# Six layers of attention and feed-forward: two passes over 32 blocks per layer, or one sequence of 192 blocks

## The diff under test

The six layers become one sequence of `G` = 192 blocks, and block `g` of it is block `g % 32` of layer `g // 32`. The pipeline is filled once and drained once. The feed-forward of a block runs inside the attention steps of later blocks, spread over five of them: shift and centering 2 steps behind, variance 3, power and spread 4, up 5, down 6. It works on 128 columns at a time and in the parts of D23 that are free between the reads of K and the next use. Centering is one matmul with a constant matrix in place of a mean matmul and a subtraction. The power of the feed-forward's variance is a 33rd column of the attention's. The weights are held twice (`RB` and `X`, `W1S`, `W2S`, `FVS`), the residual `X` is kept in DRAM meanwhile, and the rotary tables are scaled a block at a time, in every step.

```diff
-                    pool.tensor_tensor(rn[:, st % 2, :], ss[:, :], mhalf[:, :], ALU.pow).then_inc(s["powed"], 1)
...
+                    if att:
+                        pool.wait_ge(s["ss_ready"], st + 3)
+                    if "pow" in ffn:
+                        pool.wait_ge(s["eps_f"], ffn["pow"] + 1)
...
+                    if st - 6 >= 0:
+                        pool.wait_ge(s["late3"], st - 3)
+                    pool.tensor_tensor(rn[:, st % 2, lo:hi], ss[:, st % 2, lo:hi], mhalf[:, lo:hi], ALU.pow).then_inc(s["powed"], 1)
...
+                pool.tensor_tensor(TS[g % 2], TAB[:, :, n % BB, :], QSB[l % 2], ALU.mult).then_inc(s["tabs_ready"], 1)
```

ScalarE, in the order of a step (between them stand its copies, Exp and squares of the attention, as before):

```diff
+                if "shift" in ffn:
+                    b = ffn["shift"]
+                    act.wait_ge(s["y_added"], b + 1)
...
+                    shifted(XSB, b).then_inc(s["shift_f"], 1)
+                if "down" in ffn and ffn["down"] + NB < G:
...
+                    shifted(blk_cols(XN, b % NB), b).then_inc(s["xs_ready"], 1)
...
+                if ffn and st <= G + 4:
+                    act.wait_ge(s["late3"], st - 1)
+                if "up" in ffn:
...
+                    m = gelu(b, 2)
+                if "shift" in ffn:
...
+                    act.activation(SQB, D23[:, CEN_AT:CEN_AT + P], ACT.Square)
+                    m = act.activation(CEN[b % 3], D23[:, CEN_AT:CEN_AT + P], ACT.Copy)
+                if ffn and st <= G + 4:
+                    m.then_inc(s["bank3_read"], 1)
+                if "up" in ffn:
+                    b = ffn["up"]
+                    act.wait_ge(s["up01"], b + 1)
+                    gelu(b, 0)
+                    gelu(b, 1).then_inc(s["gelu"], 1)
...
                         act.activation(PTb[:, x * CH:(x + 1) * CH], PB[6 + x], ACT.Copy).then_inc(s["pt_copied"], 1)
...
+                if "spread" in ffn:
...
+                    act.activation(XAB, XHB, ACT.Identity, scale=fv[:, 0:1], bias=fv[:, 1:2]).then_inc(s["affine"], 1)
```

VectorE, behind the residual add and behind the scores:

```diff
+                if "var" in ffn:
...
+                    dve.tensor_scalar(ss[:, (st + 1) % 2, 2 * HEADS:2 * HEADS + 1], D23[:, VAR_AT:VAR_AT + 1], EPS, None, ALU.add)\
+                       .then_inc(s["eps_f"], 1)
+                if "down" in ffn:
...
+                    dve.scalar_tensor_tensor(blk_cols(XL, b % NB), D23[:, DOWN_AT:DOWN_AT + P], FVS[(b // NB) % 2][:, 8:9],
+                                             blk_cols(XL, b % NB), ALU.add, ALU.add).then_inc(s["layer_out"], 1)
...
+                if ffn and st <= G + 4:
+                    dve.wait_ge(s["bank3_read"], st - 1)
+                if "up" in ffn:
+                    if ffn["up"] >= 1:
+                        dve.wait_ge(s["down"], ffn["up"])
+                    hidden(ffn["up"], 2)
+                if "spread" in ffn:
...
+                    dve.tensor_tensor(XHB, CEN[b % 3], D23[:, SPREAD_AT:SPREAD_AT + P], ALU.mult).then_inc(s["norm_f"], 1)
+                if "up" in ffn:
+                    dve.wait_ge(s["gelu"], ffn["up"] + 1)
+                    hidden(ffn["up"], 0)
+                    hidden(ffn["up"], 1)
```

TensorE:

```diff
+            def ffn_early(st):
...
+                if "down" in ffn:
...
+                    for f, (f0, fn) in enumerate(FT):
+                        m = pe.matmul(D23[:, DOWN_AT:DOWN_AT + P], w2[0:fn, f, :], HB3[0:fn, f, :], start=(f == 0), stop=(f == 2))
+                    m.then_inc(s["down"], 1)
+                if "var" in ffn:
+                    b = ffn["var"]
+                    pe.matmul(D23[:, VAR_AT:VAR_AT + 1], SQB, mean_w[:, 0:1], start=True, stop=True).then_inc(s["var_f"], 1)
...
+            def ffn_late(st):
+
+                ffn = ffn_of(st)
+                if ffn and st + 3 < G:
+                    pe.wait_ge(s["sqk"], st + 4)
+                    pe.wait_ge(s["rotk"], st + 4)
...
+                if "up" in ffn:
+                    pe.wait_ge(s["affine"], ffn["up"] + 1)
+                    m = up(ffn["up"], 2)
+                if "spread" in ffn:
+                    pe.wait_ge(s["powed"], st + 3)
+                    m = pe.transpose(D23[:, SPREAD_AT:SPREAD_AT + P], rn[:, st % 2, 2 * HEADS:2 * HEADS + 1].to_broadcast([P, P]),
+                                     ident)
+                if "shift" in ffn:
+                    pe.wait_ge(s["shift_f"], ffn["shift"] + 1)
+                    m = pe.matmul(D23[:, CEN_AT:CEN_AT + P], center_w, XSB, start=True, stop=True)
+                if ffn and st <= G + 4:
+                    m.then_inc(s["late3"], 1)
+                if "up" in ffn:
...
+                    up(ffn["up"], 0)
+                    up(ffn["up"], 1).then_inc(s["up01"], 1)
...
+            for st in range(-3, G + 7):
+                if 0 <= st < G:
+                    turn_qk(st)
+                if 0 <= st - 2 < G:
+                    project_out(st - 2)
+                ffn_early(st)
+                if st + 3 < G:
+                    project_qk(st)
+                if 0 <= st < G:
+                    scores(st)
+                    project_v(st)
+                ffn_late(st)
+                if 0 <= st - 1 < G:
+                    turn_p(st - 1)
+                    values(st - 1)
```

More of the change, by code:

```diff
@@ L27, in build_program @@
     NB = NC * NBLK
+    G = DEPTH * NB
     BB = SEQ // P
@@ L79, in build_program @@
         V3 = sb("V3", [P, 4, CH])
-        w1 = sb("w1", [P, 2 * FF])
-        w2 = sb("w2", [P, 3, D])
-        fvec = sb("fvec", [P, 9])
+        W1S = [sb(f"w1{x}", [P, 2 * FF]) for x in range(2)]
+        W2S = [sb(f"w2{x}", [P, 3, D]) for x in range(2)]
+        FVS = [sb(f"fvec{x}", [P, 9]) for x in range(2)]
         gl = sb("gl", [P, 2, CH])
@@ L102, in build_program @@
         VW = [V2, V3]
+        GLB = hh[:, 4, 0:384].rearrange("p (f n) -> p f n", f=3)
+        HB3 = hh[:, 5, 0:384].rearrange("p (f n) -> p f n", f=3)
+        XSB, XHB = hh[:, 4, 384:512], hh[:, 5, 384:512]
+        TS = [wA[:, 2 * x:2 * x + 2, :].rearrange("p a n -> p (a n)").rearrange("p (a d) -> p a d", d=DH) for x in range(2)]
         def chunk(buf, c):
@@ L128, in build_program @@
         o_inv = sb("o_inv", [P, 16])
-        QST = [r[:, :].bitcast(bf16) for r in (RA, RB)]
+        XR = RB
+        QST = [r[:, :].bitcast(bf16) for r in (RA, X)]
         KST = [TOK[:, :, :].rearrange("p a b -> p (a b)").bitcast(bf16), XC[:, :].bitcast(bf16)]
@@ L149, in build_program @@
         RK = [sb(f"RK{i}", [P, NC * NBLK, NE]) for i in range(2)]
+        XAB, SQB = [RK[0][:, :, :].rearrange("p a e -> p (a e)")[:, x * P:(x + 1) * P] for x in range(2)]
+        CEN = [r[:, :, :].rearrange("p a e -> p (a e)")[:, x * P:(x + 1) * P] for r, x in ((RK[1], 0), (RK[1], 1), (PR, 0))]
+        QSB = [r.rearrange("p (a d) -> p a d", d=DH) for r in
+               (mxp[:, :, :, :].rearrange("p h q k -> p (h q k)"), CM[:, :, :].rearrange("p a e -> p (a e)")[:, 0:4 * DH])]
         wsum = sb("wsum", [P, NC * NBLK])
@@ L297, in windows_in, with ffn_of @@
         def windows_in(g):
-            return 16 * sum(6 if n % BB else 4 for n in (x % NB for x in range(g % 2, g + 1, 2)))
+            return 16 * sum(6 if n % BB else 4 for n in range(g % 2, g + 1, 2))
         def slot_of(h, r):
             return h if r < 2 else 1 - h
-        K_LAYER = 3
-        K_ATT = K_LAYER + DEPTH
+        K_ATT = 3
         K_MOE = K_ATT + 1
         K_RMS = K_ATT + 2
[L309 to L321, removed]
+        def ffn_of(st):
+            return {stage: st - back for stage, back in
+                    (("shift", 2), ("var", 3), ("pow", 4), ("spread", 4), ("up", 5), ("down", 6)) if 0 <= st - back < G}
+        DOWN_AT, VAR_AT = CH, CH + P
+        SPREAD_AT, CEN_AT = CH + 2 * P, CH + 3 * P
+        UP_AT = [[0, 256, 512], [128, 384, 640]]
         @block.sync
@@ L357, in straddling_windows @@
                 sp.dma_start(v[96:128, 3, :], v[64:96, 1, :]).then_inc(arrived, 16)
[L359 to L366, removed]
+            layer_weights(0)
+            sp.wait_ge(s["x1_ready"], NC)
+            sp.dma_start(xkeep, X[:, :]).then_inc(s["x_stored"], 16)
+            for n in range(G):
+                if n % NB == 10 and n // NB + 1 < DEPTH:
+                    layer_weights(n // NB + 1)
+                elif n % NB == 10:
+                    sp.wait_ge(s["y_added"], (DEPTH - 1) * NB)
+                    sp.dma_start(XR[:, :], xkeep).then_inc(s["x_back"], 16)
+                straddling_windows(n)
             sp.dma_start(wC[:, :, :], t["wC"]).then_inc(s["w1att_in"], 16)
@@ L459, in att_pool, with scaled_tables @@
                     pool.tensor_tensor(M1K[st % 3], M1K[st % 3], M2[:, 1024:2048], ALU.add).then_inc(s["addk"], 1)
[L461 to L465, removed]
+                if st + 4 < G:
+                    scaled_tables(st + 4)
+            def scaled_tables(g):
+                l, n = divmod(g, NB)
+                if n == 0:
+                    pool.wait_ge(s["tables_in"], 16)
+                    pool.wait_ge(s[f"qsb_in{l % 2}"], 16 * (l // 2 + 1))
+                if g >= 2:
```

(149 more changed lines are left out.)

320 lines of the change are left out of this document (141 added, 179 removed).

## What the kernel has to compute

```python
for i in range(6):
    x = attn_layer(shift_tokens(x), Wqkv[i], q_scale[i], k_scale[i], Wo[i]) + x
    x = ffn_layer(shift_tokens(x), ln_g[i], ln_b[i], W1[i], b1[i], W2[i], b2[i]) + x

def shift_tokens(t):                     # second half of the features comes from the token before
    a, s = jnp.split(t, 2, -1)
    s = jnp.pad(s, ((0, 0), (1, 0), (0, 0)))[:, :-1]
    return jnp.concatenate([a, s], -1)

def attn_layer(x, Wqkv, qs, ksc, Wo):    # 16 heads of 64, windows of 32 that see themselves and the one before
    q, k, v = heads(x @ Wqkv)
    q, k = l2norm(q) * qs, l2norm(k) * ksc
    q, k = rotary(q, scale), rotary(k, 1 / scale)
    return local_attention(q, k, v) @ Wo

def ffn_layer(x, g, bln, W1, b1, W2, b2):
    mu = x.mean(-1, keepdims=True)
    var = ((x - mu) ** 2).mean(-1, keepdims=True)
    xn = (x - mu) / jnp.sqrt(var + 1e-05) * g + bln
    a, gate = jnp.split(xn @ W1 + b1, 2, -1)          # 2 x 341
    return a * jax.nn.gelu(gate, approximate=False) @ W2 + b2
```

## Where the time went without the edit

| | us |
|---|---|
| median of 3 runs | 5667.62 |
| lowest and highest run | 5661.05, 5679.34 |
| the profiled execution | 5660.95 |
| its span | 5659.2 |

### Its profile

The page is one execution under the profiler, slowest core; times in us unless marked ns, Lnnn a source line. Parts: engine busy times, 40 slices in busy tenths (PEclk is TensorE's granted clock), DMA queues, the critical chain, the costliest instruction groups (busy, mean ns, idle before and its releaser), DMA issues.

```text
span 5659.2 us, 159986 instructions
## 1 busy us (share of the span) xinstructions
PE 5125.1 (91%) x71200; PEld 3078.3 (54%) x71200; DVE 3870.2 (68%) x4279; ACT 2710.5 (48%) x3489; POOL 2765.6 (49%) x1297
## 2 busy tenths in 40 slices
PE   8899889998999889988999889986899999998999
PEld 5566646664666556664666456653222222256776
DVE  5988469974889389856898398943666666723333
ACT  1565436653566346643565355642355555541111
POOL 2888458863888278844887198831111111110000
PEclk8999899998999899989999899988799999979999
DMA  1111101111111111110111111102111011000000
GB/s 53 31 37 36 54 18 38 39 35 37 37 36 40 42 28 37 38 58 12 39 37 38 40 32 35 40 21 60 20 18 18 18 27 25 2 34 2 4 4 6
DMA packets 95344, 173.49 MB, mean 31 GB/s; under 512 B 24793, under 2 KB 36706, under 8 KB 93026
## 3 DMA queue, kind: packets, MB, share of 16 engines
q1 hardware_dynamic: 91810, 154.23, 9.7%
q10 hardware_dynamic: 2880, 9.44, 1.2%
HBM read 55.71 MB, written 8.39 MB: 11 GB/s over the span
## 4 chain that ended last, share of the span: by engine, by line
PE 76%; ACT 8%; DVE 6%; issue 4%; POOL 3%; SPq 1%; DMA 1%; ACTq 0%; DVEq 0%; POOLq 0%
PE D L1171 7%; PE D L1090 6%; PE D L1105 5%; PE D L1112 5%; PE D L1022 5%; PE D L1365 4%; PE D L1287 4%; PE D L1129 4%; PE D L1070 4%; PE D L1138 3%; PE D L1140 3%; PE D L1078 3%; ACT V L673 3%; PE D L1250 3%; PE D L1270 3%
## 5 line engine op out<-in xcount | busy, mean ns | idle before, releaser
L448 POOL TENSOR_TENSOR rn<-ss,mhalf 128x32 f32<-128x32 f32 x192 | 1212.2, 6313 | 312.5 <-DVE ss L787 310.4
L897 DVE TENSOR_REDUCE mxp<-D 128x2 f32<-128x1024 f32 (+3 forms) x640 | 672.2, 1064 | 309.5 <-PE D L1254 153.8
L673 ACT ACTIVATE V<-D 128x1024 f32<-128x1024 f32 (+3 forms) x426 | 365.9, 896 | 281.4 <-PE D L1270 280.3
L457 POOL TENSOR_TENSOR XC<-XC,TOK 128x1024 f32<-128x1024 f32 x132 | 311.7, 2361 | 334.8 <-DVE TOK L845 334.6
L845 DVE TENSOR_TENSOR TOK<-D,RA 128x1024 f32<-128x1024 f32 x384 | 466.3, 1214 | 0.0
L453 POOL TENSOR_TENSOR hh<-hh,rr 128x1024 f32<-128x1024 f32 x192 | 364.6, 1899 | 207.8 <-DVE rr L815 207.6
L1171 PE MATMUL D<-PTb,V 64*64 64x32 f32 x24576 | 417.6, 222 | 53.5 <-issue 34.9
L1171 PEld LDWEIGHTS D<-PTb,V 64*64 64x64 f32 x24576 | 398.7, 138 | 95.8 <-issue 95.4
L608 ACT ACTIVATE V<-D 128x512 f32<-128x512 f32 x384 | 229.3, 597 | 445.1 <-PE D L1138 379.9
L785 DVE TENSOR_REDUCE ss<-TOK 128x32 f32<-128x2048 f32 x192 | 436.9, 2276 | 1.1 <-POOL rn L448 1.1
L1105 PE MATMUL D<-RB,XN 128*128 128x512 f32 x768 | 373.2, 609 | 40.2 <-DVE TOK L845 39.3
(11 more groups left out here) (215 smaller groups left out, 10161.9 us busy)
## 6 DMA issues: line engine op xcount, KB each, us to landing
V<-V SPq DMA_DIRECT2D x936, 64.0 KB
V<-V SPq DMA_DIRECT2D x192, 192.0 KB
RA<-tabs_dram SPq DMA_DIRECT2D x6, 2048.0 KB, 7.7
RB<-watt_dram SPq DMA_DIRECT2D x6, 2048.0 KB, 12.1
parts_dram<-hh SPq DMA_DIRECT2D x48, 128.0 KB, 2.3
RA<-parts_dram SPq DMA_DIRECT2D x12, 384.0 KB
TOK<-parts_dram ACTq DMA_DIRECT2D x36, 128.0 KB
RB<-parts_dram SPq DMA_DIRECT2D x12, 384.0 KB
```

The lines of the kernel that those rows point to most:

```text
L448: pool.tensor_tensor(rn[:, st % 2, :], ss[:, :], mhalf[:, :], ALU.pow).then_inc(s["powed"], 1)
L673: act.activation(PTE[i % 3][:, 2 * hp:2 * hp + 2, 0:CH - r * P], pair_of(("S", i + LAG, hp))[:, :].rearrange("p (h n) -> p h n", h=2)[:, : ...
L897: dve.tensor_reduce(mxp[:, 2 * hp:2 * hp + 2, qt, kc], pair_of(("F", at, hp))[:, :].rearrange("p (h n) -> p h n", h=2)[:, :, 0:keys], AX.X ...
```

## Expected

TensorE was taken to bound the steps: floor 17.0 us plus 1.3 us of waits, 18.3 us; 192 x 18.3 + 90 = 3604 us against 3727, 123 less, 5545 us. Predicted 5540 us, range 5370 to 5700.

## On the chip

New time over old: 0.9771, so faster.

The changed kernel takes 5538.04 us (median of 4 runs, 5523.18 to 5554.29) against 5666.51 us of the kernel before (4 runs): ratio 0.9771, 95% interval 0.9748 to 0.9793. The profiled executions have spans of 5538.1 and 5659.2 us, so their difference, 121.1 us, can be followed in the traces.

What follows compares the result with a forecast made beforehand.

Steps and rivals of the forecast that it cites:

- What is removed: At the layers' ends: drain, feed-forward and refill take 236 us a layer, in a stack of some 3727 us.
- TensorE's floor: In each steady step: 14.53 us plus an estimated 2.5 us of feed-forward work on TensorE gives 17.0 us.
- The wait: Ahead of the value matmuls, behind ScalarE's Gelu table load, gelus, square and copy: about 18.3 us a step, 1.3 over 17.0.
- A second chain: Variance, GpSimd's power, normalization, values, next variance: some 17.4 us a step; at that step the kernel would take 5372 us.
- A lower clock: TensorE, less busy, gets a lower clock and both chains' waits add up: step 19.5 us, kernel 5775 us; slower had chance 0.17.
- the one filling and the one drain: At the sequence's two ends: one refill and one drain stay, about 80 us left, put at 90 us in the sum.

## Looking back

### Why the prediction was right, and what was off inside it

The main cause of the outcome: at the end of every layer the kernel before drained its pipeline, ran the feed-forward alone and filled the pipeline again. Five such ends took 822 us and now take 92, and the last feed-forward and its merge took 113 us and the end now takes 25, which frees 819 us. In return the steps, which now hold the feed-forward, are longer; that costs 695 us, a stop of 18 us included. The difference is the 121 us of the profiled runs (5659.2 to 5538.1 us), or the ratio 0.977. That an unslowed step is longer by the feed-forward alone (17.78 against 14.53 us) was shown by the changed kernel without it: its unslowed steps took 14.52 us, and the kernel 4879 us in its one execution. Some 55 of the 695 us, and a stop of 17 us, stayed there, in a mean step of 15.04 us against 14.74 before: that part comes with the merged sequence and not with the feed-forward's work.

Point by point:

- What is removed. The forecast took the six layers for some 3727 us, with 236 us of drain, feed-forward and refill in each. The records show 3737 us, from 133.3 to 3870.0, so this was right. The 236 us hold attention work as well: from one copy of the value sums to the next, across the end of a layer, it is 164.4 us, 150 more than a steady step.
- TensorE's floor. The forecast added 2.5 us of feed-forward matmuls to 14.53 and got 17.0 us. With the wait filled by 0.65 us of other matmuls the step was 17.7 us, almost without idle time, so 17.0 us of it are real work. This was right too.
- The wait. The forecast said that the value matmuls would wait for ScalarE, which loads Gelu's table and runs the feed-forward's small operations ahead of the copy of the turned weights. The trace shows just that, and the copies of the turned weights moved in front of two gelus shortened the step from 17.78 to 17.38 us and the kernel from 5538 to 5436 us. Its size was off, and this is the step that failed: 1.3 us over the floor were forecast and 0.8 us came. The load is hidden in part, because it starts when the copy of V ends and runs while TensorE still computes; the same kernel without the load gave back 0.40 us of its 1.28 us in a step. The Trainium skill ("ScalarE activation tables: per-element evaluation and per-set limits", section "What a function is on this engine") says that two functions in different sets are one table load of 1283 ns apart. The trace agrees: 1.28 us, twice a step, once for Exp and once for Gelu.
- A second chain was forecast, from the feed-forward's variance through GpSimd's power, the softmax's normalization and the value matmuls to the next variance, 17.4 us long. It was wrong as a mechanism. The power takes the variance that VectorE wrote one step earlier, so it need not wait for this step's variance. It starts at once behind the sums of squares, and the normalization of the softmax behind it ends some 4.5 us before the weights are turned (2027.7 against 2032.3 us in one step). With the copies moved, the step became shorter and the power stayed as long, with 3.6 us of idle time on GpSimd ahead of it; that this step took 17.38 us, close to the forecast's 17.4, is a coincidence.
- The slowed steps. A lower clock was named only as the way to a slower kernel. It came in part: 58 of 190 intervals are over 1 us longer than 17.78, 40 of them at a granted clock below 1.00 and 18 at 1.00, mostly through a pause of TensorE's records, and the mean is 18.38 us. Filling TensorE's wait with unread matmuls took away all but 2 of them, and with them 2.3% of the kernel's time (5398 us).
- The stop of 18 us, in which VectorE waits for the residual to come back from DRAM, was not foreseen.

So the forecast of 5540 us, 2 us from the median, was nearer than its steps, and that is luck. It reckoned with 3604 us for the six layers, and they took 3614. It had 0.5 us a step too much for the wait, about 100 us in all, and some 22 us too much for the one filling and the one drain (90 forecast, 68 measured). Against that stood what it left out: the slowed steps, 114 us net over the 190 intervals, and the stop, some 19 us beyond a step.

Not settled: which length of wait, or which mix of work, lets the clock fall. Steps with the same 0.81 us wait ran unslowed for long stretches and slowed in others. The pause of TensorE's records has no shown cause. And no run moved the reload of the residual earlier.

### What to carry to other kernels

When a stage is folded into the steps of a pipeline, count both sides in the same unit: what the ends of the layers cost now, against what a step grows by, times all steps. Then follow each engine's list through one step, because the new operations stand in front of old ones that others wait for; here moving the copies of the turned weights ahead of two gelus gave 1.7% of the kernel's time. And where TensorE has a short wait in every step of a long loop, look also at the steps that are longer than the usual one: here filling the wait gave 2.3%, though an unslowed step became only 0.1 us shorter.

### What the hardware showed that was not expected

Removing TensorE work made the kernel slower, and adding useless work made it faster. With three of nine up and down matmuls of each block gone, TensorE's wait per step grew from 0.81 to 1.47 us and the kernel went from 5538 to 5624 us; with six unread matmuls in that wait it took 5393 us. With three unread matmuls in the 0.81 us wait the changed kernel took 5398 us, at a granted clock of 1.00 in a stretch where it had 0.95.

In the two spells looked at closely, a fall of the clock looks alike: value matmuls begin behind the wait, their records pause for about 1.5 us, and the transposes that follow take nearly twice their time (1.97 against 1.09 us for eight) until the clock is back. In one of them the two neighbouring steps took 4.5 us more together. The Trainium skill ("TensorE: Matmul & The Clock Gate", section "A second HAM failure mode: psum-queue depth-cycling") describes a bf16 kernel, cycling through PSUM banks, in which frequent short idle times between groups of matmuls made the clock oscillate, so that throughput was lost between bursts. The run with the wait filled agrees: all but 2 of the 58 slowed steps were gone.

But idle time alone does not tell how often steps are slowed. For each kernel, the idle time of TensorE in an unslowed step and the number of intervals over 1 us longer than that step (for the last two: than 17.78 us):

| kernel | unslowed step, us | idle in it, us | longer by over 1 us |
|---|---|---|---|
| before | 14.53 | 0.18 | 30 of 186 |
| changed, without the feed-forward | 14.52 | 0.18 | 47 of 190 |
| changed, without Gelu's table load | 17.38 | 0.67 | 51 of 190 |
| changed, copies of the turned weights moved | 17.38 | 0.64 | 47 of 190 |
| changed | 17.78 | 1.10 | 58 of 190 |
| changed, half of the up matmuls left out | 17.78 | 1.71 | 93 of 190 |
| changed, wait filled | 17.69 | 0.34 | 2 of 190 |
| half of the up matmuls left out, wait filled | 17.68 | 0.33 | 0 of 190 |

Among the kernels that run the feed-forward in the steps, more idle time goes with more slowed steps. The first two rows do not fit that: they have the least idle time and still 30 and 47 of them. So the filling is shown to remove the slowed steps here, and idle time is not shown to be their only cause; whether it is the shorter idle time or the kind of work put there that helps stays open.
